# Attention pass of a graph network: weighting of fetched rows on ScalarE, one-hots copied as words

### What is the reference?

```python
def _L1_gnn_ref(h, edge_index, adj_v, deg_v, W, b, deg_coeff, coeff_param, scale_param):
    Wh = h @ W + b
    row, col = (edge_index[0], edge_index[1])
    sc = jax.nn.softplus(deg_coeff[0] * deg_v + deg_coeff[1])
    Wr, Wc = Wh[row], Wh[col]
    dot = jnp.sum(Wr * Wc, axis=-1)
    nr = jnp.sqrt(jnp.sum(Wr * Wr, axis=-1))
    nc = jnp.sqrt(jnp.sum(Wc * Wc, axis=-1))
    sim = dot / jnp.maximum(nr * nc, EPS)
    sim_pos, sim_neg = jax.nn.relu(sim), -jax.nn.relu(-sim)
    base = adj_v * sc * (row != col).astype(Wh.dtype)
    prop_pos = jax.ops.segment_sum((base * sim_pos)[:, None] * Wc, row, num_segments=n_nodes)
    prop_neg = jax.ops.segment_sum((base * sim_neg)[:, None] * Wc, row, num_segments=n_nodes)
    coeff = jax.nn.softmax(coeff_param)
    scale = jax.nn.softplus(scale_param)
    return scale * (coeff[0] * prop_pos + coeff[1] * prop_neg + coeff[2] * Wh)
```

### What was edited?

ScalarE copies the turned one-hots of bf16 through views of 32-bit integers, with half as many elements. The product of fetched rows and weights, one VectorE operation for a step, becomes one ScalarE operation for each cell, with the weight as per-partition scale, called at the same lag ahead of `act_hi`.

```diff
+def words(v):
+    return v.rearrange("p c n -> p (c n)").bitcast(I32)
 def act_one_hots(act, i, s):
     ...
-    act.activation(ohs[s % 4][:, 0:HALVES, :], turned(0, HALVES), ACT.Copy).then_inc(S["ohs0"], 1)
+    act.activation(words(ohs[s % 4][:, 0:HALVES, :]), words(turned(0, HALVES)), ACT.Copy).then_inc(S["ohs0"], 1)
     ...
-        act.activation(ohs[s % 4][:, HALVES:m, :], turned(1, m - HALVES), ACT.Copy).then_inc(S["ohs1"], 1)
+        act.activation(words(ohs[s % 4][:, HALVES:m, :]), words(turned(1, m - HALVES)), ACT.Copy).then_inc(S["ohs1"], 1)
+def act_v(act, i, s):
+    b, q, n, m = place(i, s)
+    act.wait_ge(S["weight"], pair_of(i, s) + 1)
+    need(act, S["lo"], n - 3)
+    w = weight[s // 2 % 2]
+    for c in range(m):
+        at = s % 2 * PC + c
+        ins = act.activation(V[s % 4][:, c, :], C_[s % 4][:, c, 0:D], ACT.Copy, scale=w[:, at:at + 1])
+    ins.then_inc(S["v"], 1)
-def dve_v(dve, i, s):
-    b, q, n, m = place(i, s)
-    dve.wait_ge(S["weight"], pair_of(i, s) + 1)
-    need(dve, S["lo"], n - 3)
-    w = weight[s // 2 % 2][:, s % 2 * PC:s % 2 * PC + m].rearrange("p (c o) -> p c o", o=1).broadcast_to([P, m, D])
-    dve.tensor_tensor(V[s % 4][:, 0:m, :], C_[s % 4][:, 0:m, 0:D], w, ALU.mult).then_inc(S["v"], 1)
-flow(dve, (0, dve_turned), (3, dve_rest), (4, dve_lo), (6, dve_add), (1, dve_dot), (1, dve_weight), (2, dve_v))
+flow(dve, (0, dve_turned), (3, dve_rest), (4, dve_lo), (6, dve_add), (1, dve_dot), (1, dve_weight))
-flow(act, (1, act_one_hots), (3, act_mid), (0, act_take), (0, act_next), (2, act_hi))
+flow(act, (1, act_one_hots), (3, act_mid), (0, act_take), (0, act_next), (2, act_v), (2, act_hi))
```

### What did one profiled run look like?

One profiled execution on the slowest core, in us unless ns is written; L12 is line 12 of the kernel. 1 busy time (PEld: TensorE's weight loads), 2 busy tenths in 40 slices (PEclk: granted clock), 3 DMA queues, 4 the chain that ended last, 5 costly groups with the idle time before them and its releaser, 6 DMA issues. The chain is left out here.

```text
span 8471.6 us, 246371 instructions
## 1 busy us (share of the span) xinstructions
PE 6669.7 (79%) x83002; PEld 5853.0 (69%) x83002; DVE 6741.1 (80%) x18115; ACT 3141.9 (37%) x6101; POOL 4309.3 (51%) x3956
## 2 busy tenths in 40 slices
PE   3777566666658999999978999699975777777776
PEld 2444566666658999999967888588864555555555
DVE  6999555555558999999978888688877888888886
ACT  1000111111136666666645666466642111111111
POOL 3888777777710000000004666266645777777774
PEclk7767888899869999999989999899985656555565
DMA  6322444444423333333323344233422222222222
GB/s 98 45 42 42 107 109 109 109 111 109 109 58 108 98 96 96 98 97 97 97 65 105 102 103 103 76 103 102 103 73 53 53 53 54 53 53 53 54 54 44
DMA packets 716368, 697.61 MB, mean 82 GB/s; under 512 B 395274, under 2 KB 521326, under 8 KB 715776
## 3 DMA queue, kind: packets, MB, share of 16 engines
q1 hardware_dynamic: 588288, 539.53, 23.1%
q0 software_dynamic: 126704, 150.92, 10.2%
q10 hardware_dynamic: 912, 0.20, 0.0%
HBM read 639.58 MB, written 50.66 MB: 81 GB/s over the span
## 5 line engine op out<-in xcount | busy, mean ns | idle before, releaser
L863 POOL DMA_INDIRECT soft_G<-soft,soft_idx x1568 | 1479.5, 944 | 514.9 <-issue 475.1
L1826 POOL DMA_INDIRECT sage_chunk_rows<-sage_rows,chunk_src x672 | 1050.9, 1564 | 666.8 <-PE ps L1861 403.6
L863 POOL DMA_INDIRECT msg_G<-msg_src,msg_idx x1176 | 1110.4, 944 | 365.0 <-issue 354.8
L1870 ACT ACTIVATE sage_G<-ps 128x384 bf16<-128x384 f32 (+1 forms) x2100 | 1015.8, 484 | 676.3 <-PE ps L1881 674.5
L718 POOL MEMSET acc<- 96x1280 f32 x30 | 34.4, 1163 | 2262.9 <-POOLq L2257 2064.0
L1799 DVE TENSOR_SCALAR sage_ohd<-iota,sage_cols 128x256 bf16<-128x256 bf16 x4116 | 917.1, 285 | 195.2 <-PE ps L1893 193.2
L1881 PE MATMUL ps<-T,sage_ohT 128*128 128x192 bf16 x8232 | 1041.6, 248 | 29.7 <-DVE sage_ohT L1793 28.4
L1893 PE MATMUL ps<-sage_G,sage_ohd 128*128 128x192 bf16 x8232 | 1019.9, 245 | 0.0
L1673 PE MATMUL ps<-att_far,att_ohT 128*128 128x65 bf16 x15582 | 926.8, 194 | 106.0 <-DVE att_ohT L1612 53.0
L1673 PE MATMUL ps<-acc,att_ohT 128*128 128x65 bf16 x15582 | 922.6, 194 | 3.1 <-issue 3.1
L1673 PEld LDWEIGHTS ps<-att_far,att_ohT 128*128 128x128 bf16 x15582 | 679.9, 98 | 155.9 <-DVE att_ohT L1612 72.0
(11 more groups left out here) (489 smaller groups left out, 14250.1 us busy)
## 6 DMA issues: line engine op xcount, KB each, us to landing
sage_rows<-srow SPq DMA_DIRECT2D x336, 320.0 KB, 3.5
acc<-pair_rows SPq DMA_DIRECT2D x196, 448.0 KB, 3.8
att_rows<-pair_rows SPq DMA_DIRECT2D x147, 448.0 KB, 3.8
msg_edge<-edge_attr SPq DMA_DIRECT2D x196, 256.0 KB
msg_row<-dst_rows SPq DMA_DIRECT2D x196, 256.0 KB
soft_row<-dst_rows SPq DMA_DIRECT2D x196, 256.0 KB
soft_G<-soft,soft_idx POOLq DMA_INDIRECT x1568
sage_rows<-srow SPq DMA_DIRECT2D x84, 288.0 KB
```

What stands on the lines that cost most here:

```text
L863: eng.indirect_dma_start(B["G"][h][:, j, :], None, src_table, bass.IndirectOffsetOnAxis(ap=B["idx"][h][:, j:j + 1], axis=0)).then_inc(gath ...
L1826: pool.indirect_dma_start(chunk_rows[n % 2][:, j, :], None, sage_rows, bass.IndirectOffsetOnAxis(ap=chunk_src[:, n, j:j + 1], axis=0)).the ...
L1870: act.activation(G[s % RING][:, 0:m, :], ps[:, s % RING, 0:m * 3 * D].rearrange("p (c n) -> p c n", c=m), ACT.Copy).then_inc(S["taken"], 1)
```

### How long did it take before?

| | before |
|---|---|
| median of 3 runs | 8467.25 us (8463.85 to 8471.15) |
| profiled execution, its own time | 8473.46 us |
| its span | 8471.6 us |
| attention steps, first and last one-hot product | 2522.8 to 4366.4 us |
| PE busy, 2520 to 4374 us | 1761.80 us of 1854.00 |
| DVE busy, same stretch | 1718.57 us |
| ACT busy, same stretch | 1258.34 us |
| granted TensorE clock, same stretch | 0.99 |

### Faster or slower?

Change in run time: +1.8%.

| | before | after |
|---|---|---|
| median of 4 runs | 8469.2 us (8463.85 to 8472.47) | 8615.72 us (8613.49 to 8620.23) |
| ratio to before, 95% interval | | 1.0176 [1.0163, 1.0188] |
| profiled execution, its span | 8471.6 us | 8611.8 us |
| sums of the attention steps end (last one starts) | 4379.0 us | 4522.4 us |
| DVE idle ahead of `rest`, waiting for `hi` | 32.7 us | 345.1 us |

The change makes the kernel 146.5 us slower. All of it lies in the attention steps: their first fetch starts at 2517.7 us in place of 2522.8, and the first product of the next stage at 4639.1 us in place of 4497.5, 141.6 us later, against 140.2 us between the two spans.

What follows compares the result with a forecast made beforehand. VectorE was taken to set the attention steps' pace, TensorE close behind. Even steps lose 1.4 us for 0.62 saved, odd about break even; softened to 0.55 us net a pair, 196 x 0.55 = 108 us more: 8575 us, range 8410 to 8660.

Steps and rivals of the forecast that it cites:

- That busy time did not decide: ScalarE in the attention steps: 15 us a block added, about 6 removed, to 26, so it still fits; order decides.
- The length of V: V on ScalarE: seven scaled cells take 6 x 0.29 + 0.39 = 2.1 us, more than the copies give back.
- The rival that a cell costs 0.12 us: V on ScalarE: the strided source explains 0.28 us, a cell costs 0.12; V and `hi` nearly fit; chance of faster 0.25.
- the other side of the forecast: Attention steps: V and `hi` nearly fit under the one-hots, TensorE limits; 98 us less, 8369 us; chance of faster 0.25.
- The stall on the step behind the weights: Even steps: V and `hi` take 2.7 us after the weights, one-hots about 1.3, so VectorE stands about 1.4 us.
- The other step: Odd steps: weights are ready, but V follows ScalarE's take; a stall about eats the 0.6 us saved.
- the saving on VectorE: Attention steps: moving V takes 0.62 us a full step off VectorE.
- The limit of TensorE: Attention blocks: if V and `hi` nearly fit under the one-hots, TensorE limits a block at about 35 us, 8369 us.
- The word copies: One-hot copies on ScalarE: half the elements saves about 0.45 us on the first and 0.35 on the second.

### Why the prediction of 8575 us was right in direction and mechanism, and over a quarter too small in size

The forecast was a loss of 108 us. The kernel took 8615.7 us in place of 8469.2, 146.5 us more, ratio 1.0176 [1.0163, 1.0188].

**The main cause.** The first piece `hi` of the weighted rows V now comes too late for VectorE, which works its list strictly in order. V takes 1.77 us on ScalarE and stands between the weights of a pair of steps, which VectorE makes, and `hi`; V and `hi` take 2.4 us together. VectorE reaches `rest`, which needs `hi`, as soon as it has built the next one-hots, 1.3 us after the weights, and stands there 345 us in all, 33 us before. Everything behind `rest` in its list is late with it: dot products, weights, and the next one-hots, without which TensorE can't fetch. With VectorE's list alone reordered, dot products and weights ahead of `rest`, and no operation changed, the kernel took 8445.6 us, 170 us less. With V cut to a single copy with a constant scale, the weights left out, it took 8438.0 us. Both removed the loss: the one gave VectorE other work while `hi` is made, the other made `hi` early enough.

**That busy time did not decide: right.** The forecast said that ScalarE would still fit by its busy time. It is busy 326 of 400 us in the slower kernel, and 353 of 400 in the reordered one, which is faster.

**The length of V: right in kind, a little too long.** The forecast took seven operations at 0.29 us from start to start, 2.1 us in all, from two copies of 53 elements with a scale per partition. Measured: 339 ns each, 1.77 us for seven, so (1.77 - 0.34) / 6 = 0.24 us from start to start. The Trainium skill, "ScalarE: Activation LUTs", section "What ACT_TABLE_LOAD costs", gives 186 ns + 0.833 ns an element, about 93 ns more for a pointer operand and about 93 ns of overlap of neighbours: for 64 elements 332 ns and 239 ns, an estimate by that page, and the trace agrees. The copies' 53 elements lay 196 bytes apart and took 378 ns; whether the spacing made them longer was not tried.

**The rival that a cell costs 0.12 us: refuted.** It made the other side of the forecast, with a quarter of the chance.

**The stall on the step behind the weights: right.** The forecast had V and `hi` start with the weights and take 2.7 us, against one-hots of 1.3, so 1.4 us of stall. Measured between 2950 and 4200 us: 1.33 us in mean, on every such step, and none before; V started 0.14 us in mean after the weights had ended. With V and `hi` put ahead of the copy of the fetched rows, so that only the weights can hold V back there, this stall was still 1.24 us and the kernel took 8581.6 us, 34 us less.

**The other step: a little too long.** There the weights are ready and V waits for the copy of the fetched rows. The forecast had a stall that about eats the 0.62 us saved; measured were 0.33 us in mean, 0.10 before. For the pair, the forecast had 2.0 us of new stall; the waits for `hi` grew by 312 us over 196 pairs, 1.6 us a pair.

**The step that failed: the saving on VectorE.** The forecast set 0.62 us a step, 1.24 a pair, against the stalls. Neighbouring VectorE operations overlap (0.54 us from start to start of two that take 0.62), and an operation behind a stall overlaps with nothing ahead of it. VectorE's busy time for a block of 8 steps fell by only 35.0 - 31.6 = 3.4 us, 0.86 us for a pair. How much of the difference each of the two makes was not separated. With it, the 1.6 us of stall leave 0.74 us net a pair, 196 x 0.74 = 145 us.

The forecast took 0.55 us: 2.0 of stall, less about 0.2 for the short step of each block and the small waits already there, less 1.24. Only the small waits can be checked, 33 us or 0.17 us a pair in the kernel before. So the forecast counted 1.8 us of new stall where 1.6 came, and 1.24 us of saving where 0.86 came. The two errors work against each other, which is luck; what is left of them, 0.19 us a pair or 37 us, is nearly all that the forecast fell short by.

**The limit of TensorE: missed, without effect on the forecast.** The other side was priced at 35 us a block and 8369 us. Three kernels in which VectorE no longer waits much for `hi`, or waits where it does no harm, all took 36.5 to 36.7 us a block with TensorE busy 387 to 391 of 400 us, and 8438 to 8446 us in all. That TensorE sets this floor is read from its busy share; it was not tested by changing TensorE's work. By these three kernels the change could have gained some 30 us at best.

**The word copies: harmless.** They fell from 1023 and 805 ns to 582 and 483 (0.44 and 0.32 us saved, 0.45 and 0.35 forecast). Alone, they left the time where it was (8464.9 us against 8463.8); next to the moved V they gave back 44 us, since without them the kernel took 8659.6 us.

### What carries over to other kernels?

Before an operation is moved to an engine with room, follow what it makes ready to the next in-order list that needs it, and measure the gap that is there: here the gap was 1.3 us of one-hots, which `hi` alone (0.57 us) fitted under and V with `hi` (2.4 us) did not. Where the gap is too small, look first at the order of the waiting engine's list, since work that doesn't need the result can be put in front of the wait: here that alone took 170 us off. And price the best case by the next engine's limit: here 1.7 per cent were lost, for a gain of at most 0.4.

### What did the runs show of the hardware that was not expected?

- A copy of a bf16 pair as one int32 word from PSUM runs at about the same rate in elements on ScalarE: 1,024 bf16 elements in 1023 ns, the same bytes as 512 words in 582 ns, and 384 words in 483 ns. The one-hots' words hold only 0 or one bf16 1.0.
- The order of VectorE's list alone was worth 26 us in a kernel whose VectorE was busy 379 of 400 us and waited only 33 us for `hi`: it took 8438.1 us in place of 8463.8, ratio 0.9961 [0.9947, 0.9975]. The trace shows TensorE waiting for one-hots there for 9.0 us in place of 53.0, but why the blocks were that far from TensorE's floor before was not followed further.
